# Cross attention: the product with the values moves four heads' columns in place of one's

**Profile.** One profiled execution on the slowest core, in us unless ns is written; L12 is line 12 of the kernel. 1 busy time (PEld: TensorE's weight loads), 2 busy tenths in 40 slices (PEclk: granted clock), 3 DMA queues, 4 the chain that ended last, 5 costly groups with the idle time before them and its releaser, 6 DMA issues.

```text
span 3519.0 us, 37233 instructions
## 1 busy us (share of the span) xinstructions
PE 2756.7 (78%) x12144; PEld 1595.1 (45%) x12144; DVE 2473.3 (70%) x4930; ACT 1352.1 (38%) x2514; POOL 649.7 (18%) x457
## 2 busy tenths in 40 slices
PE   3225989996988997889997989980006999999998
PEld 2003854443764434665344854440004656556564
DVE  6995587986487996487996585016875677676766
ACT  2323316753325763324772316544341141221313
POOL 2443001341000331100333000000121040130404
PEclk9557789998899998789998799995557999999999
DMA  4001000101000001000101000105010000000000
GB/s 151 0 0 43 1 1 10 25 16 47 1 1 7 22 19 50 1 1 1 25 19 53 1 1 10 28 13 116 0 16 17 1 1 13 1 13 1 13 1 13
DMA packets 57593, 65.85 MB, mean 19 GB/s; under 512 B 27723, under 2 KB 46656, under 8 KB 56768
## 3 DMA queue, kind: packets, MB, share of 16 engines
q1 hardware_dynamic: 57408, 63.51, 6.7%
HBM read 45.22 MB, written 9.88 MB: 16 GB/s over the span
## 4 chain that ended last, share of the span: by engine, by line
PE 56%; DVE 28%; issue 5%; ACT 2%; POOL 2%; DMA 2%; DVEq 1%; SPq 0%; POOLq 0%; ACTq 0%
PE psum L1667 13%; DVE arena L542 6%; PE psum L383 6%; PE psum L931 3%; PE psum L786 3%; PE psum L1727 3%; DVE arena L537 3%; PE psum L766 3%; PE psum L1045 3%; PE psum L949 2%; PE psum L1087 2%; PE psum L777 2%; PE psum L269 2%; PE psum L373 2%; PE psum L374 2%
## 5 line engine op out<-in xcount | busy, mean ns | idle before, releaser
L1667 PE MATMUL psum<-weights,arena 128*128 128x384 f16 x3072 | 534.7, 329 | 6.1 <-DVE arena L2028 3.2
L383 PE MATMUL psum<-arena,weights 128*128 128x512 f32 (+1 forms) x1024 | 523.0, 593 | 5.0 <-ACT arena L458 5.0
L458 ACT ACTIVATE arena<-psum,minus_scale 128x512 f32<-128x512 f32 x512 | 350.7, 686 | 216.8 <-PE psum L383 215.0
L2031 DVE SCALAR_TENSOR_TENSOR arena<-psum,arena 128x384 f32<-128x384 f32 x480 | 295.8, 616 | 193.1 <-PE psum L1667 182.0
L1667 PEld LDWEIGHTS psum<-weights,arena 128*128 128x128 f16 x3072 | 304.2, 99 | 195.0 <-issue 11.6
L597 POOL TENSOR_TENSOR arena<-arena 128x1024 f32<-128x1024 f32 x128 | 274.0, 2140 | 600.7 <-DVE arena L542 600.1
L542 DVE TENSOR_TENSOR_SCAN arena<-weights,arena 128x1026 f32<-128x1026 f32 x128 | 293.9, 2296 | 19.5 <-ACT weights L451 3.8
L246 POOL TENSOR_SCALAR shifted<-mean_var 128x4 f32<-128x4 f32 x40 | 10.0, 250 | 1216.6 <-DVE mean_var L223 1216.1
L1907 POOL TENSOR_TENSOR arena<-arena 128x512 f32<-128x512 f32 x112 | 147.7, 1322 | 405.7 <-ACT arena L1848 395.3
L383 PEld LDWEIGHTS psum<-arena,weights 128*128 128x128 f32 (+1 forms) x1024 | 166.1, 163 | 98.8 <-ACT arena L458 12.1
L451 ACT ACTIVATE weights<-arena,weights 128x512 f32<-128x512 f32 x256 | 169.1, 712 | 102.8 <-DVE arena L542 102.8
(11 more groups left out here) (316 smaller groups left out, 4979.1 us busy)
## 6 DMA issues: line engine op xcount, KB each, us to landing
arena<-arena SPq DMA_DIRECT2D x64, 128.0 KB, 2.3
arena<-head_inv SPq DMA_DIRECT2D x32, 256.0 KB, 3.4
weights<-in_qkv SPq DMA_DIRECT2D x2, 3072.0 KB, 17.1
weights<-gate_upT_kept SPq DMA_DIRECT2D x4, 1408.0 KB, 6.1
x_all<-in_x SPq DMA_DIRECT2D x4, 1024.0 KB, 12.1
weights<-in_cWkv SPq DMA_DIRECT2D x4, 1024.0 KB, 10.7
out<-x_all SPq DMA_DIRECT2D x4, 1024.0 KB, 4.4
weights<-downT_kept SPq DMA_DIRECT2D x4, 640.0 KB, 7.1
```

Source lines behind the costliest of these rows:

```text
L383: pe.matmul(psum[0:rows, 3 + turn % 2, :], value_and_ones(kt, hd), expd[:, i % 2, :], start=kt == 0, stop=kt == NT - 1).then_inc(pv2_done, 1)
L458: a.activation(expd[:, i % 2, :], psum[:, i % 3, :], ACT.Exp, bias=minus_scale[:, :], scale=SCALE / QK ** 2).then_inc(exp_done, 1)
L1667: last = pe.matmul(psum[:, n % PROJ_BANKS, 0:W3], zT_parts[:, of_z, c, k * P:(k + 1) * P], w_parts[:, c, e, of_w, :], start=c == 0 and j == 0,
L2031: step_ = v.scalar_tensor_tensor(qkv[:, k, :], src, router_w[:, k, e:e + 1], qkv[:, k, :], ALU.mult, ALU.add)
```

**Timings so far.**

- Time, median of 3 runs: 3520.44 us (3519.69 to 3520.49)
- The profiled execution: 3520.67 us, span 3519.0 us
- Mean granted clock of PE: 0.872
- PE busy: 2756.7 us, 78%
- DVE busy: 2473.3 us, 70%
- ACT busy: 1352.1 us, 38%
- POOL busy: 649.7 us, 18%

**Reference program.**

```python
q = _split_heads(queries @ Wq.T + bq)
k = _split_heads(values @ Wk.T + bk)
v = _split_heads(values @ Wv.T + bv)
logits = jnp.einsum('bhqd,bhkd->bhqk', q, k) / np.sqrt(D_HEAD)
logits = jnp.where(mask == 0, jnp.float32(-1000000000.0), logits)
probs = jax.nn.softmax(logits, axis=-1)
ctx = jnp.einsum('bhqk,bhkd->bhqd', probs, v)
ctx = ctx.transpose(0, 2, 1, 3).reshape(queries.shape[0], queries.shape[1], D_EMB)
return ctx @ Wo.T + bo
```

**Modification.** Each of the 16 products of `values` moves the 17 columns of its own head and of the three heads behind it, 68 in all, and writes 68 columns of bank 6. Columns that belong to the next heads are written over by the next heads' products, which follow in PE's order. The value tile gets room for three further heads, which a DVE memset sets to zero once a batch; ACT's copy and the memset of ones are limited to the 16 heads. The number of products, their weights and all waits are as before.

```diff
-        v_ones = r.take(XH, XD + 1, rows=S2)
+        BESIDE = 4
+        v_ones = r.take(XH + BESIDE - 1, XD + 1, rows=S2)
...
                 for hd in range(XH):
-                    last = pe.matmul(psum[:, 6, hd * (XD + 1):(hd + 1) * (XD + 1)], probsT[0:S2, k % 2, hd, :],
-                                     v_ones[0:S2, hd, :], start=True, stop=True)
+                    last = pe.matmul(psum[:, 6, hd * (XD + 1):(hd + BESIDE) * (XD + 1)], probsT[0:S2, k % 2, hd, :],
+                                     v_ones[0:S2, hd:hd + BESIDE, :].rearrange("p h x -> p (h x)"), start=True, stop=True)
                 last.then_inc(pv_psum, 1)
...
-            a.activation(v_ones[0:S2, :, 0:XD], psum[0:S2, 5, 0:D].rearrange("p (h x) -> p h x", x=XD),
+            a.activation(v_ones[0:S2, 0:XH, 0:XD], psum[0:S2, 5, 0:D].rearrange("p (h x) -> p h x", x=XD),
                          ACT.Copy).then_inc(v_ready, 1)
...
-            own(v.memset(v_ones[0:S2, :, XD:XD + 1], 1.0))
+            own(v.memset(v_ones[0:S2, 0:XH, XD:XD + 1], 1.0))
+            own(v.memset(v_ones[0:S2, XH:, :], 0.0))
```

**Effect.** Change in run time: -1.1%.

The changed kernel takes 3481.06 us (median of 4 runs, 3479.65 to 3481.99) against 3520.07 in the same comparison: ratio 0.9889, 95% interval 0.9872 to 0.9906. That is 39 us less; 42 were forecast.

What follows compares the result with a forecast made beforehand. PE was taken to bound the kernel, its clock falling after the thin values blocks. 52 us less 14 for remaining falls gives 38, plus 4 in the last two tiles: 42 off 3520.44, so 3478 us, range 3452 to 3513.

Steps and rivals of the forecast that it cites:

- PE sets the pace, and its clock is the lever: Five whole tiles per batch: PE busy 243.99 of 249.56 us, granted clock 0.78; a clock staying up saves 52.0 us.
- No cost of the longer stream: Values products: 57 ns of stream hide beside the weight load within each 113 ns record; cost taken as 0.
- Rival D: Values products: stream not hidden behind weight loads, adding 44 us; no change, or 3565 us with unchanged clock; chance 0.09.
- The floor of 9.16 us a tile, 197.6 in four batches: Five whole tiles per batch, if the clock never falls: 10.82 us a tile becomes 9.16, four stretches 249.56 become 197.6.
- How many falls stay: After the values blocks, clock falls stay in 6.7 of 20 tiles, costing 14 us; gain 38 us of 52.
- One in three: Share of tiles after whose values block the clock still falls: 6.7 of 20, costing 11 to 17 us together.
- The guess from L1631: A product elsewhere with 77 rows and 256 columns stayed at 1.2 GHz, so filled rows seem to count; no separate size.
- rival B: Five whole tiles per batch: clock holds throughout, 77 rows don't matter; 61 us gained, 3460 us; chance 0.18.
- Rival C: After values blocks, falls stay: too little stream in 77 rows, or another cause such as idle gaps; 3508 to 3521; chance 0.18.
- the block at 3206.83: L1639, 32 thin records of 128x16 elsewhere: clock stayed at 1.00, so a thin block need not bring it down.
- The last two tiles: End of each batch's stage: DVE hides faster scores, later PE work gains at most 2.2 us; 1 a batch taken, 4 us.
- Memset and addresses: DVE memset of three further heads and odd-word addresses: zero taken; 0.8 us if uncovered, 8 us kept for the range.

Runs made afterwards that it cites:

- seven heads: Each values product moves seven heads' columns, 119, where the changed kernel moves four heads' 68; 3458.6 us, ratio 0.9826 to the kernel before.
- the tile alone: The changed kernel with its larger value tile, memset and moved addresses, but each product moving only its own 17 columns again; 3518.2 us, ratio 0.9995.

**Why the prediction was right, point by point.**

**PE sets the pace, and its clock is the lever.** Right. The four stretches lost 32.9 us with DVE's and ACT's work unchanged, and they gave 51.5 us with seven heads. Nothing else took over.

**No cost of the longer stream.** Right, and shown from both sides: 68 columns leave the record at 113 ns (3.61 / 32) and 119 at 114 ns, 204 make it 175, the stream's own length. Rival D fails on every one of these runs, and with it the rule of the Trainium skill ("TensorE: Matmul & The Clock Gate", Part 3, The mechanism) that a load overlaps a product only in another row group. The prediction read that section too narrowly: it also lets the load of a background weight buffer run ahead, which would fit; no run here shows by which way the loads overlap.

**The floor of 9.16 us a tile, 197.6 in four batches.** Right: 198.06, 197.97 and 197.95 in the three runs whose clock stays up. The saving to be had in the four stretches is 51.5 us against 52.0.

**How many falls stay.** This was the estimate in the sum, and the term that was a little mis-sized. I took 6.7 of 20 at 14 us together. There are 8, and they cost 216.63 - 197.6 = 19.0 us, 2.4 each. In the second and fourth batch the first block itself took 5.94 and 5.87 us. In the second, the granted clock is 1.00 until 889.80 us and 0.50 from 890.30: it fell about 1.3 us into the block and stayed down through it, so a dearer kind of fall than the ordinary 1.66 us stays too. Just before, PE had worked for only 0.99 of 1.80 us (887.00 to 888.80), between ACT's copies; with 102 and 119 columns it waits there in the same way and the clock stays up in the block. The gain of this term was 32.9 us in place of 38. "One in three" was a guess, and that it came so near is in part luck: with zeros in place of the neighbours, the same number of columns loses the clock 6 times.

**Why they stay.** The guess from L1631 that the rows count is shown by the four runs that cross columns and rows: 17 columns in 77 rows 3518.2, 17 in 128 rows 3515.2, 68 in 77 rows 3481.1, 68 in 128 rows 3462.3. The rival B (rows don't matter, the block's stream suffices) falls at that. Rival C (the falls stay) is right for 8 of 20 tiles in its first half, too little stream in 77 rows; its other half (another cause, idle gaps above all) falls with seven heads, whose gaps are the same. Two of the prediction's readings were weaker than it made them. The clock was not up right behind every L766: after the one at 396.90 it stayed at 0.50 until 402.20, a microsecond longer. And the block at 3206.83, thin in 128 rows and yet without a fall, is no guide to a thin block here: with 17 columns in 128 rows all 20 scores stay slow. Why just these 8 blocks lose the clock and their neighbours don't stays open.

**The last two tiles.** 4 us forecast, 3.6 measured, but not as 1 us in each batch: two batches gave 1.6 and 2.4, the other two nothing. In the second batch the last block became faster (3.65 us for 4.21), and the projection before it slower (1.70 for 1.01). So the sum of this term is luck. The DVE step of 12.6 us hid the faster scores there, as argued.

**Memset and addresses.** Zero, right: the run with the tile alone is within 0.9986 to 1.0004. The fast DVE form on 512 elements takes 0.43 us after the change (at 413.92), as before.

**What was left out.** About 2 us of gain lie outside these stretches, as a balance of pieces of up to 2.3 us either way. I take it that the stages begin at other moments and meet the clock at another point; that is argued and not shown. Without them the total would be further from the forecast: 32.9 + 3.6 = 36.5 us against 42.

**What to carry to other kernels.**

Look at the granted clock beside each block of products and not only at the mean. A block bound by its weight loads, with little streamed and few rows, may look fully busy and lose little itself, and the wide products behind it pay with half the clock. Moving more columns under each load is free up to the length of the load (here 102 to 119 of float32, not 204), whether the columns are useful or not. Padding the rows with zeros helped 68 columns to the full gain and 17 columns to almost none. Choose the width with some margin: at 68 columns the gain was two thirds of what 102 gave.

**What the runs showed of the hardware that I had not expected.**

The added columns may be zeros: 3480.0 against 3481.1 us, so here the clock answered to products that run, not to the data in 51 of their 68 columns. Rows of zeros count as rows as well (3462.3 us). And spare products in a wait of 4.5 us, whose results nobody reads, are worth 1.5 to 2.9 us each time, because the work behind the wait runs at full clock (the second scores in 2.35 us for 4.48).
